# Queries and rounded rows without TensorE transposes in a recurrent-attention and FFN layer, with every engine's order rewritten

## The chip, the cores and the metric

The kernel runs on one core of a Trainium2 chip. A core has TensorE for matmuls and transposes (PE in the profile, its weight loads PEld), VectorE (DVE), ScalarE (ACT), GpSimd (POOL), SyncE (SP, which here only issues transfers) and 16 DMA engines. The metric is the device time of one execution in microseconds.

## The reference

`x` and `ctx` are 4 sequences of 1024 rows of 512 floats. The layer is a gated linear attention of 4 heads of 128 (queries from x, keys and values from ctx), followed by a feed-forward network whose weights are ternary and whose activations are rounded to 8 bits.

```
q = layernorm(x);  k = v = ctx
i, f = [q, k, v] @ ig_kernel + ig_bias, [q, k, v] @ fg_kernel + fg_bias     # one each for row and head
cums = cumsum(log_sigmoid(f));  log_D[s, t] = cums[s] - cums[t] + i[t]  for t <= s, else -inf
m = max_t log_D;  D = exp(log_D - m);  C = (q k^T / sqrt(128)) * D
h = (C / (max(|sum_t C|, exp(-m)) + 1e-6)) v
x = x + (h - mean(h)) * rsqrt(var(h) + 1e-6) * outnorm_weight          # per head
y = act_quant(layernorm(x))                                            # round(127 y / max|y|), per row
g = silu(y @ Wgate^T) * (y @ Wup^T)                                    # 2048 wide, W ternary: mean|W| * {-1, 0, 1}
x = x + act_quant(g) @ Wdown^T
```

## The kernel before, in words

The program is written for each engine by hand, with semaphores between them. The work is cut into tiles of 128 rows of one sequence; a group g (0 to 7) holds the four tiles b = 0 to 3 that stand at the same place in the four sequences. The attention is computed chunk by chunk: within a tile as a 128 x 128 matrix for each head, across tiles through a 128 x 129 state for each head.

What one tile (g, b) goes through, with the functions of the program:

- **Queries.** `load_x` (SP) brings 128 x 512 of x into `xin`. `x_stats` (DVE, L1281) takes mean and variance, `x_rstd` (GpSimd, L1793 to L1799, three small instructions) makes scale and bias, `x_norm` (ScalarE, L880) writes the normalized rows `xn`, `transpose_xn` (TensorE, L545, four transposes) turns them into the PSUM bank `TPB`, and `copy_qT` (ScalarE, L900) copies them to `qT` with the factor 1/sqrt(128).
- **Scores and gates.** `score` (TensorE, L563 to L568) computes the four score matrices and the gates' sums into the two banks of `AT`; `copy_scores` (ScalarE, L910, L912) empties them. Once in a group the gates go through `transpose_gates`, `forget_rows`, `exp_soft`, `log_soft`, `cumulate_rows`, `exp_rows`, out to a small DRAM buffer, and back as `bc`, spread over 128 partitions (`spread_rows`, SP).
- **Attention.** `decay_argument`, `exp_decay` and `weigh` make CT, `weigh_q` (GpSimd, L1815) the queries for the state; `numerators` (TensorE, L622, L624) writes AT, from which `abs_sums`, `head_stats`, `head_scale` and `norm_heads` (L974) take the normalized heads into `work`. `weigh_keys`, `state_step` (L639), `fade_state` (L1865) and `state_update` (L1425) carry the state on.
- **Rounding for the FFN.** `residual` (GpSimd, L1875, L1878), `x1_stats`, `x1_rstd`, `x1_less_mean`, `x1_scale` (L1453 to L1467), then `round_x` (ScalarE, L984): it adds a large constant so that the low 16 bits of each float hold the rounded integer. `transpose_xq` (TensorE, L658) transposes those low halves into TPB, and `copy_xqT` (ScalarE, L996) takes the offset off and writes `xqT` in bf16.
- **FFN.** `gate_up(g, b, j)` (TensorE, L675) is 8 matmuls of 512 columns for each of four column blocks j, `silu` (ScalarE, L1006) and `multiply` (DVE, L1481) make h. `h_max`, `h_scale`, `round_h` (ScalarE, L1014) and `convert_h` (DVE, L1520) round it to bf16 integers, `turn_h` (SP, L425) transposes it by DMA into `hT`, `down` (TensorE, L690) is 16 matmuls into the bank `ACC`, `result` (DVE, L1531) adds, `store` (SP) writes.

`AT`, `TPB` and `ACC` are one buffer each. Tables `OPENING_TP`, `TP_ORDER`, `OPENING_AT`, `AT_ORDER` fix who writes TPB and AT in which turn. Each engine has its own written order: an `opening`, a body `iteration(it)` that runs for it = 2 to 6 in a hardware loop (in it stand attention of group it, scores of it + 1 and FFN of it - 1), and the same body for it = 7 to 9 with what falls outside left out. SP's order is also that of the one DMA queue: an issue behind a wait waits too. In the opening TensorE also runs `keep_warm` matmuls on constants (L697), while ScalarE sums and the other engines round the weights. ScalarE's table loads (for Exp, Ln and Silu) are put in automatically.

## Time and profile before

| | before |
|---|---|
| runs, us | 639.19 median (636.15, 639.19, 640.9) |
| the profiled execution's own time: its span, us | 635.9 |
| TensorE busy, us | 556.9 (88%) |
| VectorE busy, us | 491.1 (77%) |
| ScalarE busy, us | 484.1 (76%) |
| GpSimd busy, us | 321.0 (50%) |
| DMA queue of SP, share of 16 engines | 43.7% |

The span of 635.9 us goes from the first to the last instruction of the profiled execution; no other time is given for it. The shares are averages over three stages: the opening until the first `gate_up`, the steady body, and the tail. A matmul's busy time includes its way through the array, so TensorE's busy time overstates what the engine needs when matmuls follow one another.

### The profile page before, as it was taken

What the parts mean: (1) busy time and instruction counts of PE and PEld (TensorE: products, weight loads), DVE (VectorE), ACT (ScalarE), POOL (GpSimd) and SP (SyncE); (2) the same over time, 40 slices, a digit from 0 to 9 for tenths busy, and PEclk for the clock granted to TensorE, in tenths of its full rate; (3) what the DMA queues carried; (4) which work ended last, traced back from release to release, by engine and by line L of the source; (5) the groups of instructions that cost most, each with busy time, mean ns of one, the idle gap of its engine ahead of it and who ended that gap; (6) DMA issues with size and microseconds to landing.
All of it is one profiled execution on the core that took longest, in us unless ns stands there. A gap on an engine that the chain in (4) does not pass through costs nothing. (4 is left out here: it accounts for less than half of the span.)

```text
span 635.9 us, 12210 instructions
## 1 busy us (share of the span) xinstructions
PE 556.9 (88%) x3280; PEld 355.7 (56%) x3332; DVE 491.1 (77%) x1366; ACT 484.1 (76%) x755; POOL 321.0 (50%) x515
## 2 busy tenths in 40 slices
PE   7885687969899989998989998999899999989995
PEld 7785555546546645565546645665556554455432
DVE  2156876876897788968898788968898789988872
ACT  3786788585979788895889687887889697786731
POOL 4067772534663666464573566374655566245200
PEclk9979897998999999999999999999999999999998
DMA  8869302620755246520854266522663044423324
GB/s 329 368 229 330 122 2 83 183 51 1 200 144 140 49 114 189 178 51 5 224 135 116 49 165 165 148 49 41 200 158 98 15 110 123 133 39 88 74 47 118
DMA packets 100768, 80.53 MB, mean 127 GB/s; under 512 B 69248, under 2 KB 85760, under 8 KB 98176
## 3 DMA queue, kind: packets, MB, share of 16 engines
q1 hardware_dynamic: 100160, 79.71, 43.7%
q10 hardware_dynamic: 576, 0.44, 0.3%
q8 instruction: 14, 0.23, 0.2%
q14 instruction: 18, 0.15, 0.1%
HBM read 54.84 MB, written 8.52 MB: 100 GB/s over the span
## 5 line engine op out<-in xcount | busy, mean ns | idle before, releaser
L675 PE MATMUL GU<-WQ,xqT 128*128 128x512 bf16 x988 | 234.0, 382 | 16.0 <-DVE FF L1481 10.5
L675 PEld LDWEIGHTS GU<-WQ,xqT 128*128 128x128 bf16 x1024 | 97.9, 98 | 128.1 <-DVE FF L1481 17.5
L690 PE MATMUL ACC<-WQ,FF 128*128 128x512 bf16 x496 | 115.7, 382 | 6.2 <-DMA FF<-FF 5.3
L1481 DVE TENSOR_TENSOR FF<-FF,GU 128x512 f32<-128x512 f32 x128 | 86.4, 681 | 16.4 <-ACT FF L1006 10.4
L1006 ACT ACTIVATE FF<-GU,cgu 128x512 f32<-128x512 f32 x128 | 86.4, 685 | 16.0 <-PE GU L675 15.6
L690 PEld LDWEIGHTS ACC<-WQ,FF 128*128 128x128 bf16 x512 | 50.0, 98 | 63.1 <-DMA FF<-FF 7.2
L1014 ACT ACTIVATE FF<-FF,hs 128x1024 int16<-128x1024 f32 x64 | 72.4, 1148 | 10.7 <-DVE hs L1512 8.3
L974 ACT ACTIVATE work<-AT,pb 128x128 f32<-128x128 f32 x128 | 48.1, 457 | 22.3 <-POOL pb L1853 22.3
L622 PE MATMUL AT<-vext,CT 128*128 128x129 f32 x256 | 50.3, 287 | 10.3 <-DVEq L1430 6.1
L1815 POOL TENSOR_TENSOR qw<-qT,bc 128x512 f32<-128x512 f32 x28 | 36.0, 1286 | 45.3 <-DMA bc<-gate_rows 44.9
L984 ACT ACTIVATE work<-work,magic,xs 128x512 f32<-128x512 f32 x32 | 26.0, 812 | 34.3 <-DVE xs L1467 34.2
L1875 POOL TENSOR_TENSOR work<-work,norm_bc 128x512 f32<-128x512 f32 x32 | 40.8, 1273 | 17.6 <-ACT work L974 17.6
L622 PEld LDWEIGHTS AT<-vext,CT 128*128 128x128 f32 x256 | 39.1, 195 | 15.6 <-DVEq L1430 5.2
L1006 ACT ACT_TABLE_LOAD x35 | 44.9, 1283 | 1.0 <-ACT bc_rows L941 0.4
L1878 POOL TENSOR_TENSOR xin<-work,xin 128x512 f32 (+1 forms) x32 | 41.2, 1286 | 4.8 <-POOL work L1875 3.9
L624 PE MATMUL AT<-state,qw 128*128 128x129 f32 x224 | 43.3, 275 | 0.0
L639 PE MATMUL AT<-vext,ku 128*128 128x129 f32 x224 | 31.8, 285 | 11.8 <-ACT work L974 10.5
L697 PE MATMUL GU<-ones 128*128 128x128 f32 x278 | 40.1, 306 | 2.3 <-POOL ident L2010 2.3
L1500 DVE TENSOR_REDUCE amax<-FF 128x1 f32<-128x1024 f32 x32 | 38.8, 1214 | 2.0 <-DVE state L1425 1.7
L639 PEld LDWEIGHTS AT<-vext,ku 128*128 128x128 f32 x224 | 28.9, 196 | 19.9 <-issue 10.2
L1891 POOL TENSOR_SCALAR v<-mv 128x1 f32<-128x1 f32 x32 | 7.4, 233 | 64.4 <-DVE mv L1445 63.7
L1383 DVE SCALAR_TENSOR_TENSOR CT<-bc,cols,mask 128x128 f32<-128x128 f32 x128 | 38.3, 361 | 1.9 <-DVE state L1425 1.9
(122 smaller groups left out, 1094.9 us busy)
## 6 DMA issues: line engine op xcount, KB each, us to landing
bc<-gate_rows SPq DMA_DIRECT2D x32, 512.0 KB, 4.6
xin<-in_x SPq DMA_DIRECT2D x32, 256.0 KB, 5.2
kT<-in_ctx_t SPq DMA_DIRECT2D x8, 1024.0 KB, 6.9
vext<-in_ctx SPq DMA_DIRECT2D x32, 256.0 KB, 5.4
out<-FF SPq DMA_DIRECT2D x32, 256.0 KB, 4.4
WQ<-in_w_gate SPq DMA_DIRECT2D x4, 1024.0 KB, 12.9
FF<-in_w_up SPq DMA_DIRECT2D x4, 1024.0 KB, 20.7
WQ<-in_w_down SPq DMA_DIRECT2D x2, 1024.0 KB, 11.3
```

Source lines behind the costliest of these rows:

```text
L622: last = nc.tensor.matmul(dst, CT[:, r, :], vext[:, b, k, :], start=True, stop=first(g))
L624: last = nc.tensor.matmul(dst, qw[:, r, :], state[:, r, :], start=False, stop=True)
L639: last = nc.tensor.matmul(AT[:, k // 2, VW * (k % 2):VW * (k % 2 + 1)], ku[:, b, k, :], vext[:, b, k, :], start=True, stop=True)
L675: last = nc.tensor.matmul(dst, xqT[:, b, P * k:P * (k + 1)], w[:, k, 512 * j:512 * (j + 1)], start=(k == 0), stop=(k == KC - 1))
L690: last = nc.tensor.matmul(ACC[:, :], hT[:, b % 2, P * k:P * (k + 1)], WD[:, 4 * place(2, k // 4) + k % 4, :], start=(k == 0), stop=(k == J ...
L697: nc.tensor.matmul(GU[:, 3, 0:P], ones[:, :], ones[:, :], start=True, stop=True)
L974: last = nc.scalar.activation(work[:, b % 2, P * k:P * (k + 1)], AT[:, k // 2, VW * (k % 2):VW * (k % 2) + DH], ACT.Identity, bias=pb[:, 5 ...
L1006: nc.scalar.activation(sg[:, j % 2, :], GU[:, 2 * (j % 2), :], ACT.Silu, scale=cgu[:, b, 0:1]).then_inc(silu_done, 1)
L1014: nc.scalar.activation(h_whole[:, b % 2, half, :], h[:, b % 2, cut], ACT.Identity, scale=hs[:, b % 2:b % 2 + 1]).then_inc(hq_ready, 1)
L1481: V.tensor_tensor(h[:, b % 2, 512 * j:512 * (j + 1)], sg[:, j % 2, :], GU[:, 2 * (j % 2) + 1, :], ALU.mult).then_inc(h_done, 1)
L1875: G.tensor_tensor(work[:, b % 2, :], work[:, b % 2, :], norm_bc[:, :], ALU.mult).then_inc(pool_seq, 1)
L1878: G.tensor_tensor(xin[:, bass.ds(slot, 1), b, :], work[:, b % 2:b % 2 + 1, :], xin[:, bass.ds(slot, 1), b, :], ALU.add).then_inc(x1_ready, 1)
```

## The change: what it does

- **Queries.** x comes a second time as `x_t`, transposed on the host, directly into `qT` by DMA (`load_xT`). `x_stats` reads its own staged copy of x (`load_stats` into `x_staged`, a third transfer beside `load_x`, which now brings x only for the residual; `xin` has two slots for three). The four tiles' means and variances go to DRAM (`write_means`) and come back spread over 128 partitions (`spread_means`, 4 KB for each partition), and GpSimd subtracts the mean from each query in place (`center`). The queries are not divided by their standard deviation. Since each head's output is normalized, the factor is put elsewhere: `keep_floor` multiplies the floor exp(-m) by it, `head_scale` the epsilon, and `sum_gates` multiplies the queries' part of the gates by its inverse. `x_rstd` runs once in a group, 4 wide. `x_norm`, `transpose_xn` and `copy_qT` are gone.
- **Rounded rows.** `round_x` writes int16, `convert_x` (DVE) makes bf16 of it, `turn_x` (SP) transposes it by DMA into `xqT`. `transpose_xq` and `copy_xqT` are gone. TPB then serves the gates' and rows' transposes alone.
- **Smaller edits.** `keep_decay` is gone: `fade_state` reads the decay from `bc`, and `spread_rows` waits for it. The gates' matmuls of a score write columns of their own in both banks. In `x1_scale` one `tensor_scalar` becomes a `tensor_tensor`. In `h_scale` two instructions change places, and `result` waits for the older small instructions of its engine.
- **Tables by hand.** ScalarE switches between one set for Exp and Ln and one for Silu at written places.
- **All orders are new**, on the five engines, and each has a `closing` for it = 7 to 9 in place of the body. In the body, `down(oldest, 2)` and `down(oldest, 3)` and most of `gate_up(former, 0 and 1)` now stand in the next pass; in the closing the last three `down` stand behind the last `gate_up`.

The diff, cut to its core:

```diff
-        TP16 = TPB[:, :].bitcast(BF16)
-        score_banks = AT[:, :, 0:2 * GW].rearrange("p k (h c) -> p k h c", c=GW)
+        score_banks = AT[:, :, 0:3 * GW].rearrange("p k (h c) -> p k h c", c=GW)
...
-        xin = sb("xin", [P, 3, B, E])
+        xin = sb("xin", [P, 2, B, E])
         vext = sb("vext", [P, B, NH, VW])
         kT = sb("kT", [P, B, NH, P])
-        xn = sb("xn", [P, 2, E])
-
+        x_staged = sb("x_staged", [P, 2, E])
+        mean_bc = sb("mean_bc", [P, P, B, 2])
...
+            def load_xT(g, b):
+                if live((g - 1) * 4 + (b + 1)):
+                    sp.wait_ge(sg_done, (g - 1) * 4 + (b + 1))
+                    sp.wait_ge(qw_ready, (g - 1) * 4 + (b + 1))
+                sp.dma_start(qT[:, b, :, 0:P], x_t[bass.ds(row, P), E * b:E * (b + 1)].rearrange("d (h s) -> d h s", h=NH)).then_inc(xT_in[b], 16)
...
+            def write_means(g):
+                astat_at, mean_in_at = values(sp, g * 4 + 4, g * 16)
+                sp.wait_ge(astat, astat_at)
+                if live(mean_in_at):
+                    sp.wait_ge(mean_in, mean_in_at)
+                sp.dma_start(mean_dram, mv_a[:, :, :].rearrange("p b k -> p (b k)")).then_inc(mean_out, 16)
+            def spread_means(g):
+                mean_out_at, q_ready_at = values(sp, (g + 1) * 16, g * 4)
+                sp.wait_ge(mean_out, mean_out_at)
+                if live(q_ready_at):
+                    sp.wait_ge(q_ready, q_ready_at)
+                sp.dma_start(mean_bc[:, :, :, :].rearrange("p s b k -> p (s b k)"),
+                             mean_dram.rearrange("s n -> (s n)").partition_broadcast(P)).then_inc(mean_in, 16)
...
+                    sp.wait_ge(st_faded, ct_ready_at)
...
+            def turn_x(g, b):
+                n = g * 4 + b
+                xc_ready_at, u_done_at = values(sp, n + 1, g * 16 + (4 * b - 12))
+                sp.wait_ge(xc_ready, xc_ready_at)
+                if live(u_done_at):
+                    sp.wait_ge(u_done, u_done_at)
+                if step_of(g) == 0:
+                    sp.wait_ge(wsum[1], 4)
+                sp.dma_start_transpose(xqT[:, b, :].rearrange("p (k t) -> p k t", t=P),
+                                       x_16[:, b % 2, :]).then_inc(xqT_in[b], 16)
...
                oldest, former, now, coming = it - 2, it - 1, it, it + 1
+                load_v(now, 0)
+                load_stats(coming, 0)
+                turn_x(former, 0)
...
-                for k in range(NH):
-                    last = nc.tensor.transpose(TPB[:, P * k:P * (k + 1)], xn[:, b % 2, P * k:P * (k + 1)], ident[:, :])
-                last.then_inc(xn_T, 1)
...
-                nc.tensor.matmul(AT[:, 0, 0:GW], kT[:, b, 0, :], qT[:, b, 0, :], start=True, stop=False)
-                for k in range(KC):
-                    nc.tensor.matmul(AT[:, 0, P:GW], qT[:, b, k, 0:P], gate_q[:, k, :],
-                                     start=False, stop=(k == KC - 1))
-                for k in range(1, NH):
+                for k in range(NH):
                     last = nc.tensor.matmul(AT[:, k // 2, GW * (k % 2):GW * (k % 2 + 1)], kT[:, b, k, :], qT[:, b, k, :],
                                             start=True, stop=True)
+                    if k % 2 == 0:
+                        nc.tensor.matmul(AT[:, k // 2, 3 * GW - 8:3 * GW], qT[:, b, k, 0:P], gate_q[:, k, :],
+                                         start=True, stop=False)
+                        nc.tensor.matmul(AT[:, k // 2, 3 * GW - 8:3 * GW], qT[:, b, k + 1, 0:P], gate_q[:, k + 1, :],
+                                         start=False, stop=True)
...
-                    last = nc.tensor.transpose(TP16[:, P * k:P * (k + 1)], transpose_low(work[:, b % 2, :], k), ident16[:, :])
-                last.then_inc(xq_T, 1)
...
-                    xq_out_at = pe.snap(tp_use(f"xq{b}", g)) if step_of(g) is None else tp_use(f"xq{b}", g)
-                    pe.wait_ge(tp_out, xq_out_at)
+                    xqT_in_at, = values(pe, (g + 1) * 16)
+                    pe.wait_ge(xqT_in[b], xqT_in_at)
...
+            def use_exp():
+                nc.scalar.preload_act_table_set("natural_log_exp_and_others")
+            def use_silu():
+                nc.scalar.preload_act_table_set("silu_and_others")
...
-                nc.scalar.activation(xn[:, b % 2:b % 2 + 1, :], xin[:, bass.ds(slot, 1), b, :], ACT.Identity,
-                                     bias=nb[:, b:b + 1], scale=ra[:, b:b + 1]).then_inc(xn_ready, 1)
...
-                nc.scalar.activation(qT[:, b, :, 0:P], TPB[:, :].rearrange("p (h s) -> p h s", h=NH), ACT.Copy, scale=QSCALE).then_inc(tp_out, 1)
...
-                nc.scalar.activation(work[:, b % 2, :], work[:, b % 2, :], ACT.Identity, bias=magic[:, 0:1],
+                n = g * 4 + b
+                xs_ready_at, = values(act, n + 1)
+                act.wait_ge(xs_ready, xs_ready_at)
+                nc.scalar.activation(x_whole[:, b % 2, :], work[:, b % 2, :], ACT.Identity,
                                      scale=xs[:, b:b + 1]).then_inc(xq_ready, 1)
...
-                nc.scalar.activation(xqT[:, b, :], TP16[:, 0:E].bitcast(I16), ACT.Copy,
-                                     bias=-ROUND_OFFSET).then_inc(tp_out, 1)
...
+                parts_q = gate_parts[:, :, NH:NH + 2, :].rearrange("p b j c -> p b (j c)")
+                V.tensor_tensor(parts_q, parts_q, ra[:, :].broadcast_to([P, B, 16]), ALU.mult).then_inc(dve_seq, 1)
...
-                V.tensor_copy(decay[:, r], bc[:, r, 1, P - 1]).then_inc(dve_seq, 1)
...
-                V.tensor_scalar(cgu[:, b, :], mw127[:, 0:2], q2[:, 1:2], None, ALU.mult)
+                V.tensor_tensor(cgu[:, b, :], mw127[:, 0:2], q2[:, 1:2].broadcast_to([P, 2]), ALU.mult)
...
+            def convert_x(g, b):
+                dve.wait_ge(xq_ready, g * 4 + (b + 1))
+                V.tensor_copy(x_16[:, b % 2, :], x_whole[:, b % 2, :]).then_inc(xc_ready, 1)
...
+            def x_rstd(g):
+                astat_at, gates_ready_at = values(pool, g * 4 + 4, g)
+                pool.wait_ge(astat, astat_at)
+                if live(gates_ready_at):
+                    pool.wait_ge(gates_ready, gates_ready_at)
+                    pool.wait_ge(floor_kept, gates_ready_at)
+                G.tensor_scalar(va[:, :], mv_a[:, :, 1], LN_EPS, float(DH), ALU.add, ALU.mult).then_inc(pool_seq, 1)
+                s = count.next()
+                pool.wait_ge(pool_seq, s)
+                G.tensor_tensor(ra[:, :], va[:, :], minus_half[:, 0:B], ALU.pow).then_inc(pool_seq, 1)
+                s = count.next()
+                pool.wait_ge(pool_seq, s)
+                G.tensor_tensor(za[:, :], va[:, :], ra[:, :], ALU.mult).then_inc(arstd, 1)
...
+            def center(g, b):
+                xT_in_at, mean_in_at = values(pool, (g + 1) * 16, (g + 1) * 16)
+                pool.wait_ge(xT_in[b], xT_in_at)
+                pool.wait_ge(mean_in, mean_in_at)
+                G.tensor_tensor(qT[:, b, :, 0:P], qT[:, b, :, 0:P],
+                                mean_bc[:, :, b, 0].rearrange("p (k s) -> p k s", k=1).broadcast_to([P, NH, P]), ALU.subtract).then_inc(q_ready, 1)
...
-                G.tensor_tensor(state[:, r, :], state[:, r, :], decay[:, r].broadcast_to([P, NH, VW]),
+                G.tensor_tensor(state[:, r, :], state[:, r, :], bc[:, r, 1, P - 1].broadcast_to([P, NH, VW]),
...
+            def closing():
...
+                gate_up(7, 3, 3)
+                down(7, 1)
+                down(7, 2)
+                down(7, 3)
```

What the engines' orders show of it, at three places. In each, the tile that an instruction writes stands ahead of the arrow, the one that it reads behind it.

TensorE, in the loop body, around the scores of the coming group; before:

```order
L545 MATMUL TPB<-ident,xn 128x128 x4
L671 ISA
L672 REGISTER_ALU
L675 MATMUL GU<-WQ,xqT 128x512 x8
L557 REGISTER_ALU
L558 ISA
L562 ISA
L563 MATMUL AT<-qT,kT 128x136
L565 MATMUL AT<-gate_q,qT 128x8 x4
L568 MATMUL AT<-qT,kT 128x136 x3
L541 REGISTER_ALU
L545 MATMUL TPB<-ident,xn 128x128 x4
```

and now:

```order
L785 MATMUL GU<-WQ,xqT 128x512 x8
L692 ISA
L693 ISA
L697 REGISTER_ALU
L699 MATMUL AT<-qT,kT 128x136
L702 MATMUL AT<-gate_q,qT 128x8
L704 MATMUL AT<-gate_q,qT 128x8
L699 MATMUL AT<-qT,kT 128x136 x2
L702 MATMUL AT<-gate_q,qT 128x8
L704 MATMUL AT<-gate_q,qT 128x8
L699 MATMUL AT<-qT,kT 128x136
```

The transposes of xn (L545) are gone from both sides of the score, and its eight matmuls are the same number as before.

SP, at the head of the loop body; before:

```order
L357 DMA xin<-in_x 128x512
L418 ISA
L425 DMA_TRANSPOSE FF<-FF 128x16x128
L369 ISA
L369 DMA kT<-in_ctx_t 128x2048
```

and now (L503 is `turn_x(former, 0)`, L486 `turn_h(oldest, 2)`):

```order
L441 DMA vext<-in_ctx 128x4x128
L375 ISA
L377 ISA
L377 DMA x_staged<-in_x 128x512
L498 ISA
L503 DMA_TRANSPOSE xqT<-work 128x4x128
L479 ISA
L486 DMA_TRANSPOSE FF<-FF 128x16x128
L428 ISA
L428 DMA kT<-in_ctx_t 128x2048
```

The turn of x stands in the same queue as the turns of h and the loads, ahead of them here.

GpSimd, in the middle of the loop body; before:

```order
L1815 TENSOR_TENSOR qw<-qT,bc 128x512
L1865 TENSOR_TENSOR state<-state,decay 128x516
L1788 REGISTER_ALU
L1791 REGISTER_ALU
L1793 TENSOR_SCALAR va<-mv_a 128x1
L1796 TENSOR_TENSOR ra<-va,minus_half 128x1
L1799 TENSOR_SCALAR nb<-mv_a,ra 128x1
```

and now:

```order
L2073 TENSOR_TENSOR qT<-qT,mean_bc 128x4x128
L2086 REGISTER_ALU
L2088 REGISTER_ALU
L2090 TENSOR_TENSOR qw<-qT,bc 128x512
L2167 TENSOR_SCALAR v<-mv 128x1
L2170 TENSOR_TENSOR r<-v,minus_half 128x1
L2073 TENSOR_TENSOR qT<-qT,mean_bc 128x4x128 x2
L2090 TENSOR_TENSOR qw<-qT,bc 128x512
```

The small instructions for each tile's scale have left this place, and 512-wide subtractions (L2073) stand between the weighings of the queries.

## Rows read from the trace of the kernel before

**Rows 1.** The page: the span, and TensorE's busy time, share and instructions.

```profile
span 635.9 us, 12210 instructions
PE 556.9 (88%) x3280; PEld 355.7 (56%) x3332; DVE 491.1 (77%) x1366; ACT 484.1 (76%) x755; POOL 321.0 (50%) x515
```

**Rows 2.** SP in time: the keys' load, once a pass (start, us).

```profile
232.39 0.66 SPq L369 DMA_DIRECT2D kT<-in_ctx_t  x1
...
302.75 0.70 SPq L369 DMA_DIRECT2D kT<-in_ctx_t  x1
```

**Rows 3.** That pass: length, busy us (instructions) by engine, clock, DMA share, GB/s.

```profile
232.40:302.75 70.35, 64.45 (x383) 40.30 (x390) 59.14 (x168) 58.06 (x93) 39.83 (x65) 1.00 0.44 120
```

**Rows 4.** TensorE's groups in that pass: busy us, mean ns | idle before, releasers.

```profile
L675 PE MATMUL GU<-WQ,xqT 128*128 128x512 bf16 x123 | 29.0, 379 | 1.7 <-DVE FF L1481 1.0 <-ACT xqT L996 0.3
...
L545 PE MATMUL TPB<-ident,xn 128*128 128x128 f32 x16 | 2.4, 273 | 0.0
L563 PE MATMUL AT<-qT,kT 128*128 128x136 f32 x8 | 1.7, 291 | 1.0 <-ACT qT L900 1.0
L658 PE MATMUL TPB<-ident,work 128*128 128x128 bf16 x16 | 1.6, 220 | 0.6 <-ACT work L984 0.6
```

**Rows 5.** TensorE in time in that pass (start, us, instruction).

```profile
257.60 0.39 PE L658 MATMUL TPB<-ident,work 128*128 128x128 bf16 x4
257.82 1.89 PE L675 MATMUL GU<-WQ,xqT 128*128 128x512 bf16 x8
...
262.61 0.60 PE L545 MATMUL TPB<-ident,xn 128*128 128x128 f32 x4
263.05 1.89 PE L675 MATMUL GU<-WQ,xqT 128*128 128x512 bf16 x8
```

**Rows 6.** ScalarE's groups in that pass.

```profile
L1006 ACT ACT_TABLE_LOAD x5 | 6.4, 1283 | 0.1
...
L880 ACT ACTIVATE xn<-xin,nb,ra 128x512 f32 x4 | 3.3, 813 | 0.5 <-POOL nb L1799 0.4
...
L996 ACT ACTIVATE xqT<-TPB 128x512 bf16<-128x512 int16 x4 | 2.4, 588 | 0.5 <-PE TPB L658 0.5
L900 ACT ACTIVATE qT<-TPB 128x512 f32<-128x512 f32 x4 | 2.4, 588 | 0.0
```

**Rows 7.** VectorE's groups in that pass.

```profile
L1520 DVE CAST FF<-FF 128x2048 bf16<-128x2048 int16 x4 | 2.8, 688 | 0.0
...
L1465 DVE TENSOR_SCALAR cgu<-mw,q 128x2 f32<-128x2 f32 x4 | 2.0, 496 | 0.0
...
L1371 DVE COPY decay<-bc 128x4 f32<-128x4 f32 x4 | 0.5, 158 | 0.0
L1414 DVE TENSOR_TENSOR den<-sum_abs,floor_n 128x4 f32<-128x4 f32 x4 | 0.5, 128 | 0.0
```

**Rows 8.** GpSimd's groups in that pass.

```profile
L1875 POOL TENSOR_TENSOR work<-work,norm_bc 128x512 f32<-128x512 f32 x4 | 5.1, 1271 | 1.6 <-ACT work L974 1.6
...
L1850 POOL TENSOR_TENSOR pb<-pb,minus_half 128x4 f32<-128x4 f32 x4 | 4.1, 1023 | 0.3
...
L1796 POOL TENSOR_TENSOR ra<-va,minus_half 128x1 f32<-128x1 f32 x4 | 2.2, 557 | 0.3
L1793 POOL TENSOR_SCALAR va<-mv_a 128x1 f32<-128x1 f32 x4 | 1.5, 368 | 1.6 <-DVE mv_a L1284 1.4
```

**Rows 9.** The page's DMA: queue (packets, MB, share); turns of h (us to landing).

```profile
q1 hardware_dynamic: 100160, 79.71, 43.7%
...
FF<-FF SPq DMA_TRANSPOSE x32, 4.3
```

**Rows 10.** TensorE in time in the opening: the first `gate_up`.

```profile
78.14 1.67 PE L675 MATMUL GU<-WQ,xqT 128*128 128x512 bf16 x7 [0.39 <-issue]
```

**Rows 11.** The chain that ended last, its end (start us, us, what).

```profile
617.75 0.70 ACT FF L1006
...
628.89 3.64 PE ACC L690 x16
```

1381 lines of the change are left out of this document (818 added, 563 removed), and 8 rows, old and new, of tables (OPENING_AT, OPENING_TP).

## The prediction

> **What bounds the kernel now.** I read the page first: TensorE is busy 88% of 635.9 us, VectorE 77%, ScalarE 76% [rows 1]. These shares mix an opening of 78 us, in which TensorE mostly runs matmuls on constants (the first gate_up starts at 78.14 [rows 10]), with the stages that count, so I then took one pass of the loop by itself. SP loads the keys once a pass, at 232.39 and at 302.75 us [rows 2], hence a pass of 70.35 us. In it TensorE is busy 64.45 us, VectorE 59.14, ScalarE 58.06, GpSimd 39.83, at full clock and with the DMA engines used 44% [rows 3]. Four tiles a pass, so 17.6 us for each. No engine is full: TensorE is nearest with 5.9 us idle, and what ends its idle time is mostly a partner's instruction. The reader is to see in the groups that VectorE's multiply (1.0 us, ahead of gate_up), copy_qT (1.0, ahead of score), round_x (0.6, ahead of transpose_xq) and copy_xqT (0.3, ahead of gate_up) hold it [rows 4]. The kernel is a ring of four engines that wait for one another, with TensorE the fullest; an edit pays where it takes work or a handshake from TensorE, and an edit on ScalarE only by what others wait less.
>
> **The change, part by part, for one pass.**
>
> *TensorE.* It loses 16 transposes of xn and 16 of the rounded rows. Their busy time is 2.4 + 1.6 = 4.0 us [rows 4], which counts each one's way through the array. What they hold the engine is read from starts: from the four transposes of xn at 262.61 to the next instruction at 263.05 is 0.44 us, from those of the rounded rows at 257.60 to 257.82 it is 0.22 [rows 5]. Four times each: 4 x 0.44 + 4 x 0.22 = 2.6 us. I take 2.6, since nothing waits for their ends but ScalarE's copies; 4.0 is the upper bound. The score keeps its eight matmuls.
>
> *Handshakes of TensorE.* Three waits have their releaser removed: 1.0 for copy_qT, 0.6 for round_x, 0.3 for copy_xqT, in all 1.9 us [rows 4]. In their place TensorE waits for center and for turn_x. I let the 1.9 go, because the loads of x_t can be issued long before the score, and the order gives the turn a stretch of other matmuls to hide under. Bounds: below, all of it comes back and more (the first rival); above, the wait for multiply (1.0) goes too.
>
> *ScalarE.* Gone are x_norm 3.3, copy_qT 2.4, copy_xqT 2.4 us [rows 6]. The table loads at 1.283 us each [rows 6] go from 11 to 10 in a pass, 1.3 us. Together 9.4 of 58.06, so it drops to 48.7 and ceases to be a near second. This time lies beside TensorE's; I cost it at nothing, since VectorE stays as full as it was. If it counts, it is in the 1.0 of the multiply.
>
> *VectorE.* Gone: keep_decay, 0.5 [rows 7]; the tensor_scalar of 496 ns becomes a two-element tensor_tensor, nearest row the 128 ns of den [rows 7], 4 x 0.37 = 1.5 us. New: convert_x, 512 wide. Its nearest row is the same cast at four times the width, 688 ns [rows 7]; the bounds are 128 ns (a small instruction) and 688. I take 0.3, as most of a narrow instruction is its fixed part, so 1.2 us. Three small instructions more at about 0.13 to 0.26: 0.5 us. Sum: 59.1 - 2.0 + 1.7 = 58.8 us (58.1 to 60.4). VectorE is not relieved. It is next in line: if TensorE falls to 62, VectorE is 3 us behind it.
>
> *GpSimd.* Out go three small instructions for each tile: 2.2 + 1.5 us for two of them [rows 8], and a third of their kind, some 1.1. In come four subtractions 512 wide with two inputs, nearest row 1271 ns [rows 8], 5.1 us, and one x_rstd, whose power is 4 wide like the row of 1023 ns [rows 8], with its two neighbours 1.6. So 39.8 - 4.8 + 6.7 = 41.7 of some 66: it hides. But center stands between weigh_q and head_scale in order, and head_scale is what frees AT; a subtraction in the wrong moment costs TensorE up to 1.27 us.
>
> *SP and DMA.* A pass has 21 issues of SP, and gets 35. New bytes in the whole run: 8.4 MB for statistics, 8.4 for x_t, 4.2 for the means, 4.2 for the turns, together 25 beside the queue's 79.71 [rows 9]. At the same cost for a byte the share rises from 43.7% to 57%. It hides on average. The first scores now wait for four tiles' statistics, two small transfers by DRAM and a subtraction, where they waited for one tile's; the weight stages that set the first gate_up are unchanged. I put that first gate_up at 78 as before, with 4 us less and 8 us more as bounds.
>
> *The tail.* The last chain runs from the last silu at 617.75 over rounding and the turn of h to the last down at 628.89 [rows 11]: 11.1 us in which one down stands now. The closing puts the last three down behind the last gate_up, so two lie in that gap, one more than before. By the 3.64 us of the last down's 16 matmuls [rows 11], the way through the array included, one is 3.4 us, and the last gate_up comes forward by that. The chain itself keeps its length.
>
> **Sum.** A pass: 70.35 - 2.6 - 1.9 = 65.85 us, 4.5 less. From the first gate_up on there are 27 tiles with queries still to come, 27/4 = 6.75 passes' worth: 30.4 us. With the tail 33.8. Against the profiled execution's own 635.9 this gives 602.1, and the runs' median of 639.19 lies 3.3 above it, so **605** for the median.
>
> **A rule against the change.** The trace has a transpose of four 128-wide blocks at 0.22 us of TensorE, and the turns of h land 4.3 us after their issue [rows 5, 9]. The Trainium skill, "VectorE: DVE Perf Modes" (Rules for kernel authors), says to transpose 128x128 on TensorE where PSUM is an acceptable destination, and by the crossbar otherwise; its figures are 390 ns against 1309 ns. By it the second half of the change goes the wrong way. This is the first rival.
>
> **The rivals.**
>
> *The turn of x is exposed (slower).* Before, from round_x to gate_up there are four transposes and copy_xqT, 0.4 + 0.6 = 1.0 us. Now there are convert_x 0.3, SP's turn, and the landing. No row shows a turn a quarter as large; its landing is at most the 4.3 us of h's [rows 9] and at least about a quarter of it, 1.1. With 0.3 for the issue that is 1.7 to 4.9, so up to 3.9 us more for each tile. The place is the wait ahead of gate_up(g, b, 0), and behind it all of TensorE. SP's order adds to it: turn_x stands behind loads and stores that wait for state_step, result and weigh_q. From 1.1 us exposed for each tile on, the gain of 4.5 us a pass is used up. Exposed in full: 32 x 3.9 = 125 us; half of it 62, less 33.8, gives a median of 667. For it speaks that every group's first gate_up stands right behind attention; against, that `xqT` has a place for each of the four tiles and the orders run the turn a gate_up or more ahead. Chance 13%.
>
> *VectorE is the bound (no change).* It is busy 59.14 us of a pass and idle 11.2 [rows 3]. If that idle time belongs to its waits for AT and for DMAs and not to TensorE, 58.8 + 11.2 = 70.0, and only the tail remains: 6.75 x 0.35 + 3.4 = 5.8 us, a median of 633. For it: it loses next to nothing. Against: its own waits are for partners that all get lighter. Chance 15%, spread over 628 to 643.
>
> *More idle goes than I count (faster still).* With ScalarE at 49 the silus are early, and TensorE's 5.9 us idle fall to 2: a pass of 64.45 - 4.0 + 2 = 62.4, median 639 - 6.75 x 7.9 - 3.4 = 582. The AT banks, emptied by four engines in turn, speak against it. Chance 7%.
>
> **Chances and range.** The forecast has 65%, from 590 to 625: its ends are a pass of 63.5 (the upper bound of the transposes, the multiply's wait gone) and one of 68 with 5 us lost in the opening. The 8-in-10 range takes in most of the second rival: 588 to 637. A measurement of this kernel tells about 1% from no change. Faster by over 1% (under 632.8) 77%, within 1% 10%, slower by over 1% 13%.
>
> **What would show it.** In the changed kernel's trace: the keys' load of SP comes every 65 to 66 us, TensorE busy about 61 of that, ScalarE about 49, VectorE 58 to 59, GpSimd 41 to 42. Waits of gate_up for a DMA into xqT stay under 0.3 us a tile; if they sum to over 30 us in the run, the first rival holds. Waits of score for center under 1 us a pass. The opening's first gate_up within 74 to 86 us. Two down stand between the last gate_up and the last turn's landing. I am wrong if the pass is over 68 us; then its groups say whether VectorE is busy with under 8 us idle, or whether it is SP's queue that holds load_xT, spread_rows and the turns.

## The result, and the profile after

The changed kernel takes **688.8 us** (median of four runs, 678.8 to 692.1) where the kernel before takes 639.7: slower by 49 us, where the prediction was 605, faster. Two of the four runs, the profiled one (692.1 us) among them, fell in a slower state, so the ratio of **1.068** (95% interval 1.061 to 1.075) is taken from the other two, 678.8 and 687.5, by which the loss is 43 us. The shares of the loss below are told by these ratios.

From the page of the changed kernel, against [rows 1]; PEclk is the granted TensorE clock in 40 slices of the span, in tenths:

```profile
span 690.3 us, 11952 instructions
PE 591.8 (86%) x3126; PEld 366.5 (53%) x3126; DVE 540.2 (78%) x1381; ACT 412.3 (60%) x644; POOL 355.7 (52%) x474
PEclk9678885869999889999999999999999799999998
...
q1 hardware_dynamic: 141376, 104.91, 52.9%
```

ScalarE lost 72 us of work as meant. TensorE has fewer instructions and yet 35 us more busy time, and VectorE, which loses and gains small things only, 49 us more. SP loads the keys at these times, against [rows 2]:

```profile
259.77 0.66 SPq L428 DMA_DIRECT2D kT<-in_ctx_t  x1
334.95 0.81 SPq L428 DMA_DIRECT2D kT<-in_ctx_t  x1
```

and the pass between them, against [rows 3], has its length, then the busy us of PE, PEld, DVE, ACT and POOL, the clock, the DMA share and GB/s:

```profile
259.77:334.95 75.18, 66.59 (x358) 37.94 (x357) 66.72 (x169) 50.06 (x80) 44.63 (x59) 0.95 0.55 153
```

A pass takes 75.2 us instead of 70.35. VectorE is at 66.7 (forecast 58.8), GpSimd at 44.6 (41.7), ScalarE at 50.1 (48.7), and the clock is no longer full. VectorE's and GpSimd's groups in that pass, against [rows 7] and [rows 8]:

```profile
L1517 DVE SCALAR_TENSOR_TENSOR CT<-bc,cols,mask 128x128 f32<-128x128 f32 x16 | 9.4, 648 | 0.3 <-DVE cols L1490 0.3
...
L1608 DVE CAST work<-work 128x512 bf16<-128x512 int16 x4 | 2.2, 557 | 0.0
L1599 DVE TENSOR_TENSOR cgu<-mw,q 128x2 f32<-128x2 f32 x4 | 2.2, 541 | 0.0
...
L2073 POOL TENSOR_TENSOR qT<-qT,mean_bc 128x512 f32<-128x512 f32 x4 | 6.2, 1554 | 1.6 <-DMA mean_bc<-means 1.6
```

L1517 is `decay_argument`, which the change leaves alone. Over the whole run, its line in the kernel before and after (shortest, median and longest ns):

```profile
L1383 DVE SCALAR_TENSOR_TENSOR CT<-bc,cols,mask x128: 319/345/1417, 40.9 to 555.1; 128x128 f32<-128x128 f32 x128
```

```profile
L1517 DVE SCALAR_TENSOR_TENSOR CT<-bc,cols,mask x128: 336/344/1679, 55.2 to 606.6; 128x128 f32<-128x128 f32 x128
```

The medians are equal, and in both kernels some instructions are four times as long. In the changed kernel these are many more: the mean rose from 361 to 614 ns, the page's total from 38.3 to 70.7 us. The timeline of the changed kernel shows beside what:

```profile
285.47 1.28 POOL L2151 TENSOR_TENSOR work<-work,norm_bc 128x512 f32<-128x512 f32 x1
286.08 2.61 DVE L1517 SCALAR_TENSOR_TENSOR CT<-bc,cols,mask 128x128 f32<-128x128 f32 x4 [0.34 <-DVE cols L1490]
286.93 1.35 POOL L2154 TENSOR_TENSOR xin<-work,xin 128x512 f32 x1 [0.18 <-POOL work L2151]
289.82 1.87 DVE L1517 SCALAR_TENSOR_TENSOR CT<-bc,cols,mask 128x128 f32<-128x128 f32 x2
289.87 1.67 POOL L2073 TENSOR_TENSOR qT<-qT,mean_bc 128x512 f32<-128x512 f32 x1 [1.58 <-DMA mean_bc<-means]
```

Four of them take 2.61 us while GpSimd works through the residual, and two take 1.87 us beside `center`. In the kernel before, the four groups of a pass ran in GpSimd's gaps:

```profile
255.68 1.14 DVE L1383 SCALAR_TENSOR_TENSOR CT<-bc,cols,mask 128x128 f32<-128x128 f32 x4
256.94 1.27 POOL L1815 TENSOR_TENSOR qw<-qT,bc 128x512 f32<-128x512 f32 x1
```

TensorE's groups in the same pass, against [rows 4]: what holds it most now is `score`, waiting for the state update on VectorE:

```profile
L785 PE MATMUL GU<-WQ,xqT 128*128 128x512 bf16 x128 | 31.5, 394 | 2.2 <-DVE FF L1622 1.6 <-DMA xqT<-work 0.4
L699 PE MATMUL AT<-qT,kT 128*128 128x136 f32 x32 | 7.0, 321 | 3.8 <-DVEq L1564 2.9 <-ACT gate_parts L1014 0.9
```

The opening, against [rows 10], and the end, against [rows 11] (TensorE, the last silu, VectorE):

```profile
22.26 0.50 PE L699 MATMUL AT<-qT,kT 128*128 128x136 f32 x2 [3.10 <-POOL qT L2073]
23.19 1.25 PE L699 MATMUL AT<-qT,kT 128*128 128x136 f32 x4
...
86.64 3.57 PE L785 MATMUL GU<-WQ,xqT 128*128 128x512 bf16 x8 [5.38 <-DMA xqT<-work]
```

```profile
666.10 0.69 ACT L1098 ACTIVATE FF<-GU,cgu 128x512 f32<-128x512 f32 x1 [0.47 <-PE GU L785]
667.02 0.69 DVE L1622 TENSOR_TENSOR FF<-FF,GU 128x512 f32<-128x512 f32 x1 [0.42 <-ACT FF L1098]
670.42 0.75 DVE L1674 SCALAR_TENSOR_TENSOR FF<-ACC,dq,xin 128x512 f32<-128x512 f32 x1 [2.71 <-PE ACC L800]
671.09 1.21 DVE L1641 TENSOR_REDUCE amax<-FF 128x1 f32<-128x1024 f32 x1
681.74 5.17 PE L800 MATMUL ACC<-WQ,FF 128*128 128x512 bf16 x16 [6.80 <-DMA FF<-FF]
```

From the last silu to the end it is 24.2 us, where it was 18.2 (617.75 to 635.9). VectorE waits 2.71 us for the down projection of one tile before it comes to the scale of the last.

### The profile page after: what moved, and what is told of

It reads as the page before. It is cut to its first block, busy times and chain, and to the rows that moved or that the text cites. A ratio compares the mean times of both kernels' runs of the same rounds, so it can differ in the third digit from the quotient of the medians.

```text
span 690.3 us, 11952 instructions
## 1 busy us (share of the span) xinstructions
PE 591.8 (86%) x3126; PEld 366.5 (53%) x3126; DVE 540.2 (78%) x1381; ACT 412.3 (60%) x644; POOL 355.7 (52%) x474
## 3 DMA queue, kind: packets, MB, share of 16 engines
q1 hardware_dynamic: 141376, 104.91, 52.9%
## 4 chain that ended last, share of the span: by engine, by line
DVE 43%; PE 24%; issue 11%; POOL 9%; DMA 6%; ACT 4%; DVEq 2%; SPq 1%; ACTq 0%; POOLq 0%
PE GU L785 8%; PE AT L699 6%; DVE CT L1517 6%; DVE FF L1622 5%; DVE st_b L1543 4%; DVE amax L1630 3%; DVE amax L1641 3%; POOL pb L2125 3%; DVE st_a L1415 2%; DVE st L1576 2%; DVE state L1559 2%; DMA FF<-FF 2%; PE AT L704 2%; ACT work L1076 2%; PE AT L767 2%
## 5 line engine op out<-in xcount | busy, mean ns | idle before, releaser
L785 PE MATMUL GU<-WQ,xqT 128*128 128x512 bf16 x1024 | 249.9, 394 | 22.9 <-DVE FF L1622 13.4
L800 PE MATMUL ACC<-WQ,FF 128*128 128x512 bf16 x512 | 124.4, 399 | 9.6 <-DMA FF<-FF 8.6
L699 PE MATMUL AT<-qT,kT 128*128 128x136 f32 x256 | 68.8, 382 | 29.9 <-DVEq L1564 14.7
L1517 DVE SCALAR_TENSOR_TENSOR CT<-bc,cols,mask 128x128 f32<-128x128 f32 x128 | 70.7, 614 | 2.0 <-DVE cols L1490 2.0
L699 PEld LDWEIGHTS AT<-qT,kT 128*128 128x128 f32 x256 | 48.5, 246 | 38.9 <-DVEq L1564 18.1
L2073 POOL TENSOR_TENSOR qT<-qT,mean_bc 128x512 f32<-128x512 f32 x32 | 48.6, 1530 | 30.7 <-DMA mean_bc<-means 26.4
L2114 POOL TENSOR_SCALAR pb<-den,ez 128x4 f32<-128x4 f32 x32 | 12.4, 389 | 84.0 <-DVE den L1548 83.9
L1012 ACT ACTIVATE scores<-AT 128x512 f32<-128x512 f32 x32 | 19.1, 597 | 54.1 <-PE AT L699 52.9
L807 PE MATMUL GU<-ones 128*128 128x128 f32 x328 | 45.5, 303 | 2.0 <-POOLq L2326 2.0
L807 PEld LDWEIGHTS GU<-ones 128*128 128x128 f32 x328 | 44.5, 220 | 2.0 <-POOLq L2326 2.0
```

Source lines behind the costliest of these rows:

```text
L699: last = nc.tensor.matmul(AT[:, k // 2, GW * (k % 2):GW * (k % 2 + 1)], kT[:, b, k, :], qT[:, b, k, :], start=True, stop=True)
L785: last = nc.tensor.matmul(dst, xqT[:, b, P * k:P * (k + 1)], w[:, k, 512 * j:512 * (j + 1)], start=(k == 0), stop=(k == KC - 1))
L800: last = nc.tensor.matmul(ACC[:, :], hT[:, b % 2, P * k:P * (k + 1)], WD[:, 4 * place(2, k // 4) + k % 4, :], start=(k == 0), stop=(k == J ...
L807: nc.tensor.matmul(GU[:, 3, 0:P], ones[:, :], ones[:, :], start=True, stop=True)
L1517: last = V.scalar_tensor_tensor(CT[:, r, :], bc[:, r, 0, :], cols[:, 0, r:r + 1], mask[:, :], ALU.subtract, ALU.max)
L2073: G.tensor_tensor(qT[:, b, :, 0:P], qT[:, b, :, 0:P], mean_bc[:, :, b, 0].rearrange("p (k s) -> p k s", k=1).broadcast_to([P, NH, P]), ALU ...
```

## The experiments

**Theory 1**: VectorE's instructions with two SBUF inputs are held up by GpSimd's, and `center` and the new orders bring them together. **Theory 2**: the lower TensorE clock is the cause. **Theory 3**: the turn of x, or its queue. **Theory 4**: the opening's longer chain. The times below are medians of four to seven runs (m1_bench ran once), each with its ratio to the kernel before on the same chip and the 95% interval of that ratio. The diffs are cut to the lines that matter.

### e1_mask: one input of decay_argument in PSUM

```diff
-                    last = V.scalar_tensor_tensor(CT[:, r, :], bc[:, r, 0, :], cols[:, 0, r:r + 1], mask[:, :],
+                    last = V.scalar_tensor_tensor(CT[:, r, :], bc[:, r, 0, :], cols[:, 0, r:r + 1], TPB[:, 384:512],
...
+            V.tensor_copy(TPB[:, 384:512], mask[:, :]).then_inc(dve_seq, 1)
```

> The changed kernel with one copy more: the 128x128 mask that decay_argument reads lies in a spare part of a PSUM bank, so that each of its 128 instructions has one large input in SBUF (the row spread) and one in PSUM instead of two in SBUF. Theory 1 (GpSimd and VectorE hold each other up at SBUF, and the centring and the new orders put them side by side): the instruction's mean falls from 614 ns to near the 345 ns that it took before the change, some 34 us of VectorE's 540 us; about half of it lies on the path, so 689 us becomes 665 to 678 us. Theory 2 (TensorE's granted clock falls around the scores, for whatever reason it waits there): the mean may fall, the time stays within 4 us of the changed kernel. Theory 3 (the DMA turn of x and the queue are exposed): time unchanged. Theory 4 (the loss is the opening's longer chain alone): under 3 us.

662.4 us, ratio 1.036 (1.030 to 1.043). The instruction over the run, and a pass:

```profile
L1517 DVE SCALAR_TENSOR_TENSOR CT<-bc,cols,TPB x128: 334/340/349, 47.1 to 566.1; 128x128 f32<-128x128 f32 x128
```

```profile
313.11:384.64 71.53, 66.42 (x359) 39.02 (x358) 61.73 (x169) 50.12 (x79) 43.82 (x59) 0.95 0.58 161
```

No instruction is longer than 349 ns, and the pass is 3.6 us shorter (the profiled execution, 652.7 us, is the fastest of five). The ratio falls from 1.068 to 1.036 with GpSimd's work unchanged, so 3.2 of the 6.8% are back, some 20 us. (The medians of all runs lie 26 us apart.) Theory 1 holds for about half of the loss.

### e2_nocenter, e5_mask_nocenter: the subtraction cut

```diff
-                G.tensor_tensor(qT[:, b, :, 0:P], qT[:, b, :, 0:P],
-                                mean_bc[:, :, b, 0].rearrange("p (k s) -> p k s", k=1).broadcast_to([P, NH, P]), ALU.subtract).then_inc(q_ready, 1)
+                G.tensor_tensor(qT[:, b, 0, 0:1], qT[:, b, 0, 0:1], mean_bc[:, 0, b, 0:1], ALU.subtract).then_inc(q_ready, 1)
```

> The changed kernel with the centring's subtraction cut to one column of one head: GpSimd's instruction stays in its place with its waits, but the queries are not centred (the output is another). It takes 32 instructions of 1530 ns off GpSimd. Theory 1: decay_argument's mean falls only for those beside a centring, to 480 to 560 ns, and weigh_q comes earlier, so 689 us becomes 660 to 675 us. Theory 2: time falls only if the scores come sooner, 2 to 6 us. Theory 3: unchanged. Theory 4: the opening's four centrings are 1.5 us each and only the first lies ahead of the first score, so 2 to 5 us.

664.5 us, ratio 1.039 (1.030 to 1.047); the mean of `decay_argument` is 515 ns.

> The mask in PSUM and the centring's subtraction cut to one column, together (the queries are not centred, so the output is another). Alone the first took 26 us off the changed kernel's 689 us and the second 24 us. Theory 1 (both work through VectorE's stretched instructions): they overlap, so together they give 30 to 40 us, not 50: 650 to 659 us, with convert_x and weigh nearer to their undisturbed 280 and 730 ns. Theory 5 (the centring costs through its own place on GpSimd's queue, ahead of weigh_q and of the scores): they add up, 635 to 645 us.

656.9 us, ratio 1.025 (1.020 to 1.030). By the ratios the two alone give 3.2 and 2.9%, together 4.3%. So more than half of what `center` costs goes through the same instructions. The other 1.1%, some 7 us, is left with the mask in PSUM; the interval of each ratio is 0.5 to 0.9% to either side, so these shares are rough.

### e3_warm: idle multiplications around the scores

> The changed kernel with idle multiplications on TensorE in the loop: 24 of 128x128 ahead of the first scores of a pass and 8 each between the scores and the numerators, into a bank that nobody reads then; nothing waits for them. Theory 2: the two stretches of 3.4 us at half clock in each pass go, and with them 3 to 4 us per pass of 75.2, so 689 us becomes 668 to 676 us. Theory 1: the waits are on VectorE, the fillers only fill them, so the granted clock rises and the time stays within 4 us or gets worse by the fillers' own time (56 instructions of about 55 to 107 ns, 3 to 6 us per pass at most). Theories 3 and 4: as theory 1.

```diff
+                fill(coming, 24)
                 score(coming, 0)
```

696.2 us, ratio 1.085 (1.076 to 1.094). The passes' clock is full, yet they take 77.6 to 78.6 us. TensorE is busy 74.5 us of them, 11 more than the mended kernel needs at full clock (63.5, below), so the 56 fillers cost twice what I had counted. The full clock brought nothing back here, but with this much filling it is no clean test.

### e4_noturn: gate_up doesn't wait for the turn of x

> The changed kernel with the DMA turn of the rounded x kept in its place in the queue but writing to a tile of its own, while gate_up waits for convert_x only and reads a tile that holds other numbers (the feed-forward's input is not x). It takes the turn's latency, about 4 us from issue to landing, off the path and leaves its traffic. Theory 3: gate_up's waits for xqT (7.9 us in all) and what starts late behind them go, 8 to 20 us less, 669 to 681 us. Theories 1 and 2: 0 to 5 us. Theory 4: the first gate_up comes 5.4 us sooner, and that is all.

```diff
-                sp.dma_start_transpose(xqT[:, b, :].rearrange("p (k t) -> p k t", t=P),
+                sp.dma_start_transpose(xqD[:, b, :].rearrange("p (k t) -> p k t", t=P),
...
-                    pe.wait_ge(xqT_in[b], xqT_in_at)
+                    n_at, = values(pe, g * 4 + (b + 1))
+                    pe.wait_ge(xc_ready, n_at)
```

686.0 us, ratio 1.072 (1.065 to 1.079), against 1.068 for the changed kernel: nothing gained. The turn's latency ahead of gate_up is not the loss. Its traffic and its place in SP's queue stayed as they were here.

### m1_bench: the disputed cost by itself

> The changed kernel with a measurement added behind its end: six kinds of VectorE instructions, each first alone and then beside GpSimd's subtraction of the centring (two 128x512 inputs in SBUF), which is also run alone. Its total time means nothing. Theory 1: decay_argument's instruction with both large inputs in SBUF takes 340 ns alone and 600 to 850 ns beside GpSimd; with the mask in PSUM 340 ns in both; the int16 to bf16 cast 280 and over 500 ns; a reduction with one SBUF input and a product of SBUF and PSUM unchanged (680 ns); the 128x2 product of two SBUF inputs longer too. The subtraction: 1270 ns alone and longer beside VectorE's two-input forms, if the hold-up is mutual, or 1520 ns in both, if its strided second input is what makes it dearer than the 1270 ns of residual's. Rival: all six kinds stretch alike, by bandwidth.

Six kinds of VectorE instructions, in part alone and in part beside the subtractions (shortest, median, longest ns):

```profile
L2040 DVE SCALAR_TENSOR_TENSOR CT<-bc,cols,mask x24: 337/883/1662, 683.9 to 705.1; 128x128 f32<-128x128 f32 x24
L2043 DVE SCALAR_TENSOR_TENSOR CT<-bc,cols,TPB x24: 339/340/346, 705.5 to 711.7; 128x128 f32<-128x128 f32 x24
L2046 DVE CAST work<-work x32: 278/280/1601, 712.1 to 734.1; 128x512 bf16<-128x512 int16 x32
L2049 DVE TENSOR_TENSOR cgu<-mw,q x48: 147/155/1479, 734.5 to 748.6; 128x2 f32<-128x2 f32 x48
L2052 DVE TENSOR_REDUCE st<-scores x16: 674/678/686, 748.8 to 757.9; 128x1 f32<-128x512 f32 x16
L2055 DVE TENSOR_TENSOR scores<-bc,GU x16: 677/679/687, 758.7 to 767.9; 128x512 f32<-128x512 f32 x16
L2381 POOL TENSOR_TENSOR ku<-qT,mean_bc x52: 1502/1519/1591, 684.0 to 773.7; 128x512 f32<-128x512 f32 x52
```

From 684.2 to 702.5 us twelve of the first kind stand beside back-to-back subtractions. They start 1.5 us apart and take 1.41 to 1.66 us each, for 0.34 alone: one for each subtraction. It is not bandwidth: a product of two numbers for each partition is held up to 1479 ns, while a reduction of 512 numbers and a product of SBUF and PSUM keep their time. The cast, with one input, is held up too. GpSimd's instruction hardly is: 1591 ns at most, 1502 at least. This is what the Trainium skill, "SBUF — State Buffer" (Who interferes with whom), states: VectorE with two SBUF inputs, or in a mode that uses both port pairs, as casts can be, shares a port pair with a GpSimd instruction that reads SBUF, and the later one waits for the whole of the other. The six lines above agree with it where VectorE is the one that waits; no run shows GpSimd waiting.

### e7_pe_order and e8_tail: TensorE's waits, and the end

```diff
-                numerators(now, 0)
                 gate_up(former, 2, 2)
+                numerators(now, 0)
...
                 score(coming, 2)
-                score(coming, 3)
                 gate_up(former, 3, 1)
+                score(coming, 3)
```

> The mask in PSUM, and two steps of TensorE's table exchanged in each pass: gate_up(former,2,2) goes ahead of numerators(now,0), and gate_up(former,3,1) between the last two scores, so that TensorE doesn't stand 0.87 us for ScalarE's copy of the scores at either place. With the mask alone 5.9 us of each pass still ran at half the TensorE clock, beginning behind the second of these waits. Theory 2 in its weaker form (with the mask in place the clock is the next bound): the two waits and about 3 us of half-clock time go, 3 to 4.5 us per pass, 662 us becomes 642 to 650 us. Against it (VectorE's 61.7 us per pass and its chain are the bound, and the clock follows it): the waits reappear elsewhere on TensorE and the time stays within 4 us of 662 us.

661.8 us, ratio 1.031 (1.024 to 1.038): no change against e1_mask. Its passes at full clock take 70.0 us, one with a stretch at half clock 71.9. The same loop has such a stretch in three of four passes in e8_tail's trace and in none of e10_openwarm's, so the exchange doesn't govern the clock.

```diff
-                result(7, 1, 1)
                 h_scale(7, 3)
+                result(7, 1, 1)
```

> The kernel of the run before, and one exchange on VectorE at the very end: h_scale of the last chunk goes ahead of the result of the down projection before it. In the changed kernel VectorE waited 2.71 us for that projection and wrote its result before it came to the last chunk's scale, 3.4 us after the last product; from the last silu to the end it took 24.2 us where the kernel before took 18.2 us. If that order is the cause of the longer tail: 3 to 4 us less than the run before it, and 20 to 21 us from the last silu to the end. If the two transposes in one queue and the last down at half clock are it: under 1 us.

652.6 us, ratio 1.019 (1.014 to 1.024), 1.2% less and so more than either theory gave. The trace has 18.1 us from the last silu to the end, as before the change:

```profile
635.77 0.69 ACT L1098 ACTIVATE FF<-GU,cgu 128x512 f32<-128x512 f32 x1 [0.47 <-PE GU L785]
637.41 1.22 DVE L1641 TENSOR_REDUCE amax<-FF 128x1 f32<-128x1024 f32 x1
650.58 0.75 DVE L1674 SCALAR_TENSOR_TENSOR FF<-ACC,dq,xin 128x512 f32<-128x512 f32 x1 [5.20 <-PE ACC L800]
```

One exchange is worth 6 us in the trace. It is more than the 3.4 us by which the scale comes sooner: the last turn also leaves apart from the one before it, and the last down runs at full clock, 3.6 for 5.2 us (in e11_open_nocenter, with the same exchange, it took 5.3).

### e10_openwarm and e11_open_nocenter: the opening

> The kernel with the mask in PSUM, the two exchanges on TensorE and the one on VectorE at the end (652.6 us), and 84 idle multiplications instead of 68 ahead of the first scores. In one profile of these kernels TensorE stood 1.15 us for the first centred queries and kept its full clock, and the four groups of scores took 10.7 us; in the others it stood 3.1 to 3.8 us, the clock fell to half and the same groups took 17.5 us and more. Theory 4 (the opening's longer chain, with the fallen clock in it, is what is left against the kernel before): the 16 more cover 3.7 us of the wait, the scores end some 6 us sooner, and the time falls from 652.6 to 645 to 649 us. Against it (the first gate_up waits for the weights' rounding on VectorE and GpSimd, whatever the scores do): under 2 us.

```diff
-                keep_warm(68)
+                keep_warm(84)
```

646.8 us, ratio 1.011 (1.006 to 1.016), 6 us less. The first gate_up stands as in the kernel before:

```profile
78.86 3.57 PE L785 MATMUL GU<-WQ,xqT 128*128 128x512 bf16 x8 [5.74 <-DVE WQ L1704]
```

Four passes can now be compared, from SP's fourth load of the keys to its eighth and last, one trace of each kernel:

| | four passes, us | mean clock | VectorE busy, us |
|---|---|---|---|
| kernel before | 281.7 | 1.00 | 237.4 |
| changed kernel | 304.5 | 0.94 | 267.6 |
| e1_mask | 287.4 | 0.95 | 248.1 |
| e7_pe_order | 285.5 | 0.98 | 249.3 |
| e10_openwarm | 280.4 | 1.00 | 249.0 |

The mask in PSUM gives back 17 of the 23 us that these passes lost, and the rest is gone where the clock stays full; that the full clock is the cause of this rest, no run shows by itself.

> The same base (652.6 us), with the first chunk's queries passed on as soon as they have landed: GpSimd neither waits for the means' way through DRAM nor subtracts in that chunk (its queries are not centred, so the output is another), and 60 idle multiplications stand ahead of the scores. It bounds what the means' way costs in the opening. Theory 4: the first scores start at 18.5 to 19.5 us (the keys land then) instead of 23.5, at full clock, and 8 to 11 us go, 642 to 645 us. Against it: under 3 us, since the rounding of the weights sets the first gate_up.

655.4 us, ratio 1.023 (1.017 to 1.029): nothing gained. Its scores start at 21.0 us, for 23.5, but TensorE stood 2.63 us ahead of them, and the first gate_up comes at 83.3. So the way of the means costs the opening little by its length and much by the wait in which TensorE's clock falls. The profiles of the changed kernel's versions fall in two groups. After a wait of 0 to 1.15 us ahead of the first scores the four groups of them took 10.7 us (e1_mask, granted clock 1.00), and the first gate_up came at 75.5 to 78.9. After 1.87 to 5.43 us they took up to 17.5 us (the changed kernel, granted clock 0.51), and it came at 83.3 to 90.3; the two runs with compact means below, whose means come later, had it at 93.9 and 95.6. Why the wait itself varies by some microseconds between executions, the runs don't settle.

### e12_dve_half, b2_dve_half, e13_down_half, e14_lightpool: what sets the mended pass

With contention, end and opening mended, a pass at full clock takes 70 us, not 65.85. Each engine in turn was relieved.

```diff
-                V.tensor_reduce(amax[:, 0:1], h[:, b % 2, 0:1024], AX_X, ALU.max, apply_absolute_value=True).then_inc(dve_seq, 1)
+                V.tensor_reduce(amax[:, 0:1], h[:, b % 2, 0:512], AX_X, ALU.max, apply_absolute_value=True).then_inc(dve_seq, 1)
...
-                V.tensor_reduce(amax[:, 2:3], h[:, b % 2, 1024:2048], AX_X, ALU.max, apply_absolute_value=True).then_inc(dve_seq, 1)
+                V.tensor_reduce(amax[:, 2:3], h[:, b % 2, 1024:1536], AX_X, ALU.max, apply_absolute_value=True).then_inc(dve_seq, 1)
```

> The same base, with VectorE's two reductions of h over 512 columns each instead of 1024 (the scale of h is then taken from half its columns, so the output is another): 8 instructions of 1.21 us in a pass become 0.68 us, 4.3 us less of VectorE's 62 us per pass and nothing else. Theory 6 (with the contention gone VectorE's chain still sets the pass of 71.8 us): the pass shortens by 2.5 to 4.5 us, and the time falls to 630 to 638 us. Against it (TensorE, 63.2 us of work per pass at full clock and what it waits for from GpSimd and ScalarE, sets the pass): 0 to 1 us per pass, 647 to 653 us.

659.6 us, ratio 1.028 (1.021 to 1.034): not faster, and above both forecasts. Its passes take 72.9 to 74.7 us, where e8_tail, its base, has 71.4 to 71.9. VectorE's busy time hardly fell, since other instructions now stand beside GpSimd's: `weigh` takes 1128 ns for 774 in the loop. A pass of it:

```profile
248.60:323.04 74.44, 65.85 (x358) 39.29 (x357) 61.49 (x170) 49.76 (x80) 44.38 (x59) 0.95 0.57 155
```

> The kernel before the change, with the same cut of VectorE's reductions of h (the output is another): 4.3 us less of VectorE's 59.1 us in a pass of 70.35 us. The prediction took TensorE for the bound of this pass: then the time stays within 4 us of 640 us, apart from up to 2 us in the opening and the tail. If VectorE's chain set the pass here too, 20 us and more would go.

635.6 us, ratio 0.991 (0.987 to 0.994); the kernel before gains 4.7 us in all. VectorE's busy time falls by 2.8 us a pass and the pass by 0.6, so VectorE was not its bound.

```diff
-                for k in range(JT):
+                for k in range(0, JT, 2):
...
-                                            start=(k == 0), stop=(k == JT - 1))
+                                            start=(k == 0), stop=(k == JT - 2))
```

> The mended kernel with 84 idle multiplications (646.8 us; its passes at full clock take 69.8 to 70.1 us), with every second of the 16 multiplications of a down projection left out (the output is another): 32 of about 226 ns less in a pass, 7.2 us of TensorE's 63.5. If TensorE still binds the pass as the prediction had it: passes of 63 to 65 us and 600 to 612 us in all. If another engine's chain sets the 70 us: passes of 68 to 70 us (72 where the clock falls in the gaps) and 635 to 650 us.

661.7 us, ratio 1.036 (1.030 to 1.042), 15 us above its base and above both forecasts; why the whole takes that much longer the runs don't settle. With TensorE at 58 us its passes take 71.2 to 73.8 us, each with a stretch at the lower clock. Even if the 1.9 us of such a stretch (e7) are taken off, an estimate of 69.3 us is left, where TensorE as the bound asked for 63 to 65. **TensorE's work does not set the pass of the changed kernel.**

```diff
+                G.tensor_tensor(qT[:, b, 0, 0:1], qT[:, b, 0, 0:1], mean_bc[:, 0, b, 0:1], ALU.subtract).then_inc(q_ready, 1)
...
-                G.tensor_tensor(work[:, b % 2, :], work[:, b % 2, :], norm_bc[:, :], ALU.mult).then_inc(pool_seq, 1)
+                G.tensor_tensor(work[:, b % 2, 0:1], work[:, b % 2, 0:1], norm_bc[:, 0:1], ALU.mult).then_inc(pool_seq, 1)
...
-                G.tensor_tensor(xin[:, bass.ds(slot, 1), b, :], work[:, b % 2:b % 2 + 1, :], xin[:, bass.ds(slot, 1), b, :],
+                G.tensor_tensor(xin[:, bass.ds(slot, 1), b, 0:1], work[:, b % 2:b % 2 + 1, 0:1], xin[:, bass.ds(slot, 1), b, 0:1],
```

> The same base (646.8 us), with GpSimd's subtraction of the centring and the two instructions of the residual cut to one column each (queries not centred, x1 without the heads' share: the output is another), 12 instructions of 1.27 to 1.52 us in a pass, 16 us of GpSimd's 43.8. Its other two-input work stays. Theory 1 in full (what keeps the mended pass at 70 us and not at the forecast 65.85 us is still GpSimd's work, by what it adds to VectorE's casts, weigh and the 128x2 product, 3 us per pass, and by its own place in the chain from the heads to x1): passes of 66 to 68 us, 618 to 634 us. If TensorE binds: 69 to 70 us per pass and 640 to 648 us.

625.9 us, ratio 0.979 (0.975 to 0.984). The mended kernel's pass, the one with half of down, and this one:

```profile
310.62:380.39 69.77, 63.48 (x359) 36.97 (x358) 61.77 (x170) 49.99 (x79) 43.85 (x59) 1.00 0.60 165
```

```profile
321.82:393.30 71.48, 58.45 (x327) 34.14 (x326) 61.92 (x169) 50.06 (x79) 43.80 (x59) 0.98 0.58 161
```

```profile
305.07:372.52 67.45, 62.27 (x357) 37.31 (x357) 59.02 (x170) 49.73 (x79) 29.43 (x59) 1.00 0.63 171
```

Of the three engines only GpSimd's relief shortened the pass, and it took 2.7 us off VectorE as well. It was also much the largest: 14.4 us of busy time, against 5.0 on TensorE and next to nothing net on VectorE.

### b3_turn: the turn of x alone, in the kernel before

It takes `round_x`, `convert_x`, `turn_x` and the wait in `gate_up` from the change, and leaves queries and all other orders as before.

> The kernel before with one part of the change alone: the rounded x is written as int16, converted on VectorE and turned by the DMA; TensorE's transposes of it and ScalarE's copies back go, and the tables are otherwise those of before. Per pass: about 1.2 us less on TensorE (16 transposes of bf16), 4 copies of 0.7 us less on ScalarE, 4 casts of 0.3 us more on VectorE. By the prediction's own sum for this part (TensorE binds the pass of 70.2 us): 1.2 to 2 us less per pass, 628 to 634 us for 640. If the turn's 2.5 to 3 us of latency and its place in the queue cost more than they save (theory 3, in a kernel without centring): 640 to 650 us. If nothing of it lies on the path: 637 to 643 us.

642.7 us, ratio 1.006 (1.002 to 1.010). Its passes take 71.4, 71.3, 70.1 and 69.8 us, together 282.6 for 281.7. In the last two TensorE is busy 63.8 for 64.5, ScalarE 55.9 to 56.0 for 58.0, VectorE 60 to 61 for 59.2. The half of the change that takes work off TensorE without any centring gains nothing.

### e15_keys_act, e17_compact, e18_compact_keys

> The mended kernel (646.8 us, GpSimd 43.8 us and ScalarE 50 us in a pass of 70.0), with the weighing of the keys in the loop moved from GpSimd (4 instructions of 1.07 us per pass) to ScalarE (16 of 128x128 at 0.35 to 0.46 us, 6 to 7 us per pass). Theory 7 (the pass is set by a chain through GpSimd and VectorE, and less GpSimd work shortens it: 14.4 us off GpSimd took 2.6 us off the pass and 21 us off the time): in proportion 0.8 us per pass and 6 us in all, 638 to 643 us, if ScalarE has the room. Against it: ScalarE's 57 us with its own place in the same chain (silu, norm_heads) cost as much as is gained, 644 to 652 us.

646.9 us, ratio 1.012 (1.008 to 1.015), no change. GpSimd falls to 39.7 us and ScalarE rises to 54; the profiled execution's passes take 70.9 to 72.7. Either GpSimd's amount as such is not the bound, or ScalarE's 4 us more cost what it gained; the run doesn't tell these apart. What e14 took away also stood in the chain from the means to the scores and from the heads to x1.

The edit of e17_compact, the first place of it:

```diff
-                sp.dma_start(mean_dram, mv_a[:, :, :].rearrange("p b k -> p (b k)")).then_inc(mean_out, 16)
+                sp.dma_start(mean_dram.rearrange("b s -> s b"), mv_a[:, :, 0], allow_slow_non_contiguous=True).then_inc(mean_out, 16)
```

> The same base (646.8 us), with the means alone written to DRAM, one row for each chunk, so that the spread is 256 KB instead of 512 and GpSimd's subtraction reads its second input without gaps. If the gaps (one number used of eight) are what makes the subtraction 1520 ns, it takes the 1270 ns of residual's: 1 us per pass off GpSimd. Theory 7: 0.2 to 0.5 us per pass; with the smaller spread 643 to 646 us. If the write of single numbers (512 of 4 bytes) lands later than the 4.9 us of before, the opening's first scores come later and it is 647 to 652 us.

694.4 us, ratio 1.088 (1.081 to 1.094), **48 us slower** than its base, far outside what I expected.

> Both changes together, the keys on ScalarE and the compact means: 5.2 us less of GpSimd's 43.8 us per pass. Theory 7: 1 us per pass, 637 to 641 us, level with the kernel before (640 us). Against it: the worse of the two alone.

692.9 us, ratio 1.080 (1.071 to 1.088), the same. The subtraction did fall to 1270 ns in the passes, so the gaps in its second input are what made it 1520. But GpSimd waits longer ahead of it, 60.3 us for the means in the run where it was 26.0 (e10_openwarm, then e17_compact):

```profile
L2076 POOL TENSOR_TENSOR qT<-qT,mean_bc 128x512 f32<-128x512 f32 x32 | 48.5, 1522 | 37.4 <-DMA mean_bc<-means 26.0
```

```profile
L2076 POOL TENSOR_TENSOR qT<-qT,mean_bc 128x512 f32<-128x512 f32 x32 | 41.5, 1303 | 69.4 <-DMA mean_bc<-means 60.3
```

The write, KB and median us to landing in the mended kernel and here:

```profile
means<-mv_a SPq DMA_DIRECT2D x8, 4.0 KB, 5.1
```

```profile
means<-mv_a SPq DMA_DIRECT2D x8, 2.0 KB, 11.0
```

and SP's queue in a pass of each, from the write to what follows the spread:

```profile
330.26 0.32 SPq L403 DMA_DIRECT2D means<-mv_a  x1
...
337.15 0.34 SPq L415 DMA_DIRECT2D mean_bc<-means  x1
339.95 1.97 SPq L486 DMA_TRANSPOSE FF<-FF  x1
```

```profile
366.07 0.37 SPq L403 DMA_DIRECT2D means<-mv_a  x1
...
378.59 0.34 SPq L415 DMA_DIRECT2D mean_bc<-means  x1
379.12 3.02 SPq L486 DMA_TRANSPOSE FF<-FF  x1
```

From write to spread it takes 5.6 us more, and that pass 5 us more (74.9 for 70); over the four passes it is 308.2 for 280.4, 7 us a pass, and the first gate_up comes 17 us later. The added wait comes back in full, so the way of the means and the queue in which SP waits for it had no room to spare in these passes.

## Why the prediction was wrong, step by step

- *VectorE: 59.1 - 2.0 + 1.7 = 58.8 us.* **This step failed, and it is what made the kernel slower.** It took each instruction's price from the kernel before, where it had other neighbours on GpSimd. VectorE measured 66.7. Of the 7.9 us more, 4.9 are `decay_argument`, which the sum left at its old price; `convert_x` is 557 ns there for the 300 taken (280 alone, as the bench shows), 1.0 us, and the two-element product 541 for 128, 1.7 us. With the mask in PSUM, 3.2 of the 6.8% came back.
- *GpSimd: 41.7 us, "it hides".* 44.6: the subtraction is 1.52 us, not 1.27, because its second input has gaps, and the rest of the 2.9 us is spread over small instructions and `fade_state`, 1.17 us for 1.05. And it does not hide: it holds VectorE up, and e14 and e17 show its work and its wait for the means on the path.
- *TensorE: 2.6 us less, and the pass follows.* **This step failed too, and it is why nothing was gained.** In passes at full clock its busy time fell from 64.5 to 63.5, so 1.0. The gates' matmuls of the score, as many as before but in two groups, are busy 5.2 us for 3.8. And e13 shows that the pass doesn't follow TensorE's work. That the kernel before was bound by TensorE remains unproved: b3 took 0.7 us off it there without a gain, and b2 speaks against VectorE.
- *Handshakes: 1.9 us go.* They went and others came: 2.9 us for the state update, 0.9 for the copy of the scores [L699 above], against 1.9. That center had time, because its loads can be issued early, failed for the means: e17 shows their way through SP's queue without room to spare.
- *ScalarE: 48.7, costed at nothing.* 50.1, with ten table loads as counted. No run shows the time taken off it as worth anything.
- *SP and DMA: 25 MB more, it hides.* The bytes came as counted, 25.2 MB (104.91 less 79.71). What was not costed is the order of the queue, in which SP waits for the means.
- *The opening: 78 us.* 86.6, just past my bound of 86. Not the queries' longer way as such (e11), but the clock that falls while TensorE waits (e10: 6 us).
- *The tail: -3.4 us.* +6.0. The downs do stand where I put them, but I followed TensorE only and not VectorE's order, where the result of one tile precedes the scale of the last.
- *The clock* was full in the passes of the kernel before and I kept it so. In the changed kernel's passes it was 0.91 to 0.95, and a pass with a stretch at half clock is 1.9 us longer than its neighbours (71.9 against 70.0 in e7).
- *First rival, the turn of x is exposed:* slower came true, but not by its mechanism, so its sign was luck. gate_up waits 7.9 us for the turn in the whole run, e4 gains nothing, and b3 loses 0.6%. The Trainium skill, "VectorE: DVE Perf Modes" (Rules for kernel authors), has the turn as the wrong way where PSUM is an acceptable destination. This case has that much for it: 2.5 us from issue to landing in the changed kernel's trace, and nothing gained. *Second rival, VectorE the bound:* closest for the changed kernel, yet its price, no change, left out that VectorE would grow.

By the ratios the 6.8% are then: 3.2 for `decay_argument` beside GpSimd, 0.5 with the exchange on TensorE (inside the noise), 1.2 for the end, 0.8 for the opening's clock, and 1.1, some 7 us, by which e10_openwarm still lies above the kernel before. Its passes are equal to that kernel's, and so, nearly, are its first gate_up (78.9 for 78.1 us) and its time from the last silu to the end (18.1 for 18.2). So what is left lies between these, in the stretch from the first gate_up to the loop or in the closing, whose orders are new too; no run took them apart.

Where in the ring of handshakes those equal passes are bound is **not settled**: the means' way and GpSimd's place are on the path, TensorE's work is not, and e12 did not manage to take work off VectorE. No complete version of the changed kernel was faster than the kernel before; the nearest is e10_openwarm at 1.011.

## What to carry to other kernels

Before adding work to GpSimd, list VectorE's instructions with two SBUF inputs and its casts that could fall beside it: their price is then GpSimd's instruction, not their own, and moving one input to PSUM can remove it. A duration read from a trace holds for the neighbours it had there; a new order changes it. When work is taken off the fullest engine of a ring, first ask by an experiment that shortens it whether the ring follows, and read every in-order queue, the DMA queue and the end included, for what now stands ahead of what.

## What the hardware showed that I had not expected

- A VectorE product of 128x2 numbers, 155 ns, took up to 1479 ns beside GpSimd; a 512-wide reduction beside the same kept 678.
- Taking 4.3 us a pass off VectorE (e12) left it at 61.0 to 62.6 us, where its base has 61.8 to 63.2: other instructions slid beside GpSimd's and were held up.
- GpSimd's subtraction is 1520 ns with one number used of eight in its second input and 1270 without gaps.
- The same 512 means, written as 4-byte pieces instead of 32-byte rows, land in 11.0 us instead of 5.1.
- After 1.15 us of waiting TensorE took 10.7 us for four groups of scores, at a granted clock of 1.00 (2.4 GHz); after 3.1 us of waiting it took 17.5 us for the same, at 0.51 (the lower level, 1.2 GHz).
